# Two dense layers: the gated second bias as one rounded product of three stacked terms, made two steps later

### Which function is being tuned?

```python
def _L0_ffn_ref(x, Wg, W1, b1, W2, b2):
    ...
    probs = jax.nn.softmax(xm @ Wg, axis=-1)
    top_p, top_i = jax.lax.top_k(probs, TOPK)
    gates = jnp.zeros((T, E), dtype=probs.dtype).at[jnp.arange(T)[:, None], top_i].set(top_p)
    h = jax.nn.gelu(jnp.einsum('td,edh->teh', xm, W1) + b1[None])
    y = jnp.einsum('teh,eho->teo', h, W2) + b2[None]
    out = jnp.einsum('te,teo->to', gates, y)

def _L2_ffn_ref(x, rw, rb, w1, b1, w2, b2):
    ...
    leaf_probs = _leaf_probs(flat_x, rw, rb)
    h = jnp.einsum('nd,edh->neh', flat_x, w1) + b1[None]
    h = jax.nn.gelu(h, approximate=False)
    y = jnp.einsum('neh,ehd->ned', h, w2) + b2[None]
    out = jnp.einsum('ned,ne->nd', y, leaf_probs)
```

### What was edited?

The seed becomes one product of rounded (fp32r) operands over 72 rows. The rows 0 to 7, 32 to 39 and 64 to 71 hold the three terms: high gates by high bias, high gates by low bias, low gates by high bias; the rows between are zero. b2 is loaded three times, GpSimd clears the tile, rounds it and subtracts for the low part. VectorE copies the gates into three places; they are transposed together, rounded and, for the third term, subtracted. TensorE makes the seed at the end of step 5 instead of step 3, and VectorE adds it there. The second product of step 4 no longer waits for this sum. For that, steps 4 to 7 are unrolled on TensorE and VectorE in these two layers, and the loop has one pass fewer. The tile of zeros that opens two banks early in the kernel is now a view of one that VectorE clears.

```diff
--- before.py
+++ after.py
@@ -31,6 +31,8 @@
 BRIDGE = {"l0g": 0, "l0f": 11, "l1g": 12, "l1f": 35, "l2g": 20, "l2f": 23, "l3g": 11, "l3f": 3}
 BRIDGE_L3G_OUT = (15, 21)
 HOT_GROUP = 4
+SEED_ROWS = 72
+SEED_AT = 5
 HOTS_AHEAD = 5
 COUNTS_AHEAD = 6
 AHEAD = 2
@@ -79,12 +81,15 @@
         return self.g0 + 2 * (s - 1) if s <= self.n else self.g0 + 2 * self.n - 1
 
     def loops(self):
-        return (self.n - 4) // 4
-
-
-L0F = Pipe("l0f", G_L0F, 16, 2, 0, 1, ACT.Gelu_apprx_tanh, biased=0, widened=0, rounded=2, routed=0)
-L2F = Pipe("l2f", G_L2F, 32, 4, 16, 1 + 8 + 1, ACT.Gelu, biased=16, widened=16 - WIDE_SLOTS, rounded=2, routed=0)
-L3F = Pipe("l3f", G_L3F, 18, 2, 16 + 32, 1 + 8 + 1 + 16, ACT.Silu, lead=2)
+        return (self.n - 4) // 4 - (0 if self.lead else 1)
+
+    def first_looped(self):
+        return 4 if self.lead else 8
+
+
+L0F = Pipe("l0f", G_L0F, 16, 2, 0, 0, ACT.Gelu_apprx_tanh, biased=0, widened=0, rounded=2, routed=0)
+L2F = Pipe("l2f", G_L2F, 32, 4, 16, 8, ACT.Gelu, biased=16, widened=16 - WIDE_SLOTS, rounded=2, routed=0)
+L3F = Pipe("l3f", G_L3F, 18, 2, 16 + 32, 8 + 16, ACT.Silu, lead=2)
 COL_HALVES = [slice(0, D // 2), slice(D // 2, D)]
 
 
@@ -164,7 +169,8 @@
         scratch = sb("scratch", [P, 4 * D])
         affine = sb("affine", [P, 4, D])
         side = sb("side", [P, KC, 256])
-        b2 = sb("b2", [33, D])
+        b2 = sb("b2", [SEED_ROWS, D])
+        b2_hl = sb("b2_hl", [SEED_ROWS, D], F32R)
         brow = sb("brow", [65, D])
         ones = sb("ones", [65, P])
         sel_all = sb("sel_all", [P, E8, P], F32R)
@@ -194,6 +200,8 @@
         ab = sb("ab", [P, 2])
         gates = sb("gates", [P, 16])
         gT = sb("gT", [E8, P])
+        gates3 = sb("gates3", [P, 3, 32])
+        gT3 = sb("gT3", [SEED_ROWS, P], F32R)
         row = sb("row", [P, 8, E8])
         st = sb("st", [P, 6])
         mv = sb("mv", [P, 2])
@@ -202,7 +210,7 @@
         half = sb("half", [16, 2])
         warm = sb("warm", [P, 1])
         sel_cols = sb("sel_cols", [P, E8])
-        opener = sb("opener", [1, D], mybir.dt.bfloat16)
+        opener = bias_hl[0:1, 0:D // 2].bitcast(mybir.dt.bfloat16)
 
         src_hot = raw[:, RAW_SLOTS - 2].rearrange("p c n -> p (c n)").rearrange("p (k n) -> p k n", n=P)
         dst_hot = raw[:, RAW_SLOTS - 1].rearrange("p c n -> p (c n)").rearrange("p (k n) -> p k n", n=P)
@@ -288,7 +296,9 @@
                         small(l2g_raw[top:top + E8, :], A["L2_gnn_bl"].rearrange("e l n -> (e l) n"), "bl_in")
                     small(wg0[:], A["L0_ffn_Wg"], "wg0_in")
                 if g == 5:
-                    small(b2[0:E8, :], A["L0_ffn_b2"], "b2_l0")
+                    sp.wait_ge(sm("b2_zero"), 1)
+                    for top in (0, 32, 64):
+                        small(b2[top:top + E8, :], A["L0_ffn_b2"], "b2_l0")
                 if g == RAW_SLOTS - 2:
                     sp.wait_ge(sm("weighed"), EC)
                     sp.wait_ge(sm("counted"), EC)
@@ -350,7 +360,17 @@
             link(pool.memset(mhalf[:], -0.5))
             pool.iota(iota_t[:], pattern=[[1, P]], base=0, channel_multiplier=0,
                       allow_small_or_imprecise_dtypes=True).then_inc(sm("consts"), 1)
-            pool.memset(opener[:], 0.0).then_inc(sm("opener"), 1)
+            pool.memset(b2[:], 0.0).then_inc(sm("b2_zero"), 1)
+            pool.memset(gates3[:], 0.0).then_inc(sm("gates3_zero"), 1)
+
+            def split_b2(loaded):
+
+                pool.wait_ge(sm(loaded), 48)
+                link(pool.tensor_copy(b2_hl[:], b2[:]))
+                rows = slice(32, 32 + E8)
+                pool.tensor_tensor(b2_hl[rows, :], b2[rows, :], b2_hl[rows, :].bitcast(F32), ALU.subtract).then_inc(
+                    sm("b2_split"), 1)
+                pool.wait_ge(sm("b2_split"), 1 if loaded == "b2_l0" else 2)
 
             def inv_std(tag):
 
@@ -370,6 +390,7 @@
                                     pattern=[[0, 1]], channel_multiplier=1))
             pool.affine_select(out=half[:, 1:2], in_=half[:, 1:2], compare_op=ALU.is_gt, fill=-1.0, base=8,
                                pattern=[[0, 1]], channel_multiplier=-1).then_inc(sm("half"), 1)
+            split_b2("b2_l0")
 
             def widen(pipe, s):
 
@@ -383,6 +404,8 @@
                                          channels=P).then_inc(widened, 1)
 
             for tag in NORMED[1:]:
+                if tag == "l2f":
+                    split_b2("b2_l2")
                 inv_std(tag)
                 pipe = {"l0f": L0F, "l2f": L2F}.get(tag)
                 if pipe is not None:
@@ -489,7 +512,7 @@
 
                 for s in range(4):
                     step(s)
-                loops = pipe.loops() - (1 if pipe.biased is not None else 0)
+                loops = (pipe.n - 4) // 4 - (1 if pipe.biased is not None else 0)
                 with act.Fori(0, loops) as it:
                     for s in range(4, 8):
                         step(s, it)
@@ -584,7 +607,8 @@
             act.wait_ge(small_done, 2)
             for e in range(4, E8):
                 small(l2_bias_row(e), A["L2_ffn_b1"][e:e + 1, :], "l2_bias_in")
-            small(b2[0:E8, :], A["L2_ffn_b2"], "b2_l2")
+            for top in (0, 32, 64):
+                small(b2[top:top + E8, :], A["L2_ffn_b2"], "b2_l2")
             round_x("l2g", True)
             round_turned("l2g_xagg", y[0], aggT_hi[:, 0], "l2g_xagghi")
             def round_agg(s):
@@ -768,10 +792,16 @@
                 pe.wait_ge(sm("gates"), nth("gates", tag))
                 pe.transpose(ms[0:n, 0:P], gates[:, 0:n], ident[:]).then_inc(sm("gT"), 1)
 
+            def turn_gates3(tag):
+                pe.wait_ge(sm("gates"), nth("gates", tag))
+                pe.transpose(ms[0:SEED_ROWS, 0:P], gates3[:].rearrange("p a n -> p (a n)")[:, 0:SEED_ROWS],
+                             ident[:]).then_inc(sm("gT"), 1)
+
             def seed(tag, dst):
 
                 pe.wait_ge(sm("gTs"), nth("gTs", tag))
-                return pe.matmul(dst, gT[:], b2[0:E8, :], start=True, stop=True)
+                pe.wait_ge(sm("b2_split"), nth("seed", tag))
+                return pe.matmul(dst, gT3[:], b2_hl[:], start=True, stop=True)
 
             def pipeline(pipe, router, seeded, between=None):
                 def step(s, it=None):
@@ -796,7 +826,7 @@
                     if s == 0 and not pipe.lead and pipe is not L0F:
                         router()
                     if s == 3 and seeded:
-                        turn_gates(pipe.tag, E8)
+                        turn_gates3(pipe.tag)
                     if 1 <= s <= pipe.n:
                         if s - 1 < pipe.lead:
                             pe.wait_ge(sm("shared_ready"), s)
@@ -816,16 +846,17 @@
                         else:
                             product(g, y[((s - 2) // 2) % 2][:], hT_hi[:, s % 2], hT_lo[:, s % 2],
                                     s % 2 == 0, s % 2 == 1, it, low=(hT_lo_ready, at(pipe.turned + s - 1, 4, it)))
-                    if s == 3 and seeded:
+                    if s == SEED_AT and it is None and seeded:
                         seed(pipe.tag, wt[0][:]).then_inc(sm("seed"), 1)
                     if between is not None and it is None:
                         between(s)
-                for s in range(4):
+                first = pipe.first_looped()
+                for s in range(first):
                     step(s)
                 with pe.Fori(0, pipe.loops()) as it:
-                    for s in range(4, 8):
+                    for s in range(first, first + 4):
                         step(s, it)
-                for s in range(4 + 4 * pipe.loops(), pipe.n + 2):
+                for s in range(first + 4 * pipe.loops(), pipe.n + 2):
                     step(s)
 
             pe.wait_ge(sm("consts"), 1)
@@ -861,9 +892,9 @@
             pe.wait_ge(sm("l0g_x12s"), 2)
             pe.matmul(ms[:, 0:P], h[:, 0, 0:P], h[:, 0, P:2 * P], start=True, stop=True).then_inc(sm("l0g_sim"), 1)
             weighted_edges(range(HOTS_AHEAD, EC))
-            pe.wait_ge(sm("opener"), 1)
+            pe.wait_ge(sm("bias_zero"), 1)
             for bank_ap in pre:
-                pe.matmul(bank_ap[:], opener[0:1, 0:P], opener[0:1, :], start=True, stop=True).then_inc(
+                pe.matmul(bank_ap[:], opener[:, 0:P], opener[:, :], start=True, stop=True).then_inc(
                     sm("pre_opened"), 1)
             counted_edges(range(COUNTS_AHEAD))
             pe.wait_ge(sm("l0g_a"), 1)
@@ -1082,7 +1113,7 @@
             last.then_inc(sm("l3g_f1"), 1)
             pe.wait_ge(sm("l3g_f1s"), 1)
             for bank_ap, cols in zip((y[0], pre[0]), COL_HALVES):
-                pe.matmul(bank_ap[:, 0:D // 2], fT[:], b2[:, cols], start=True, stop=True).then_inc(sm("l3g_f2"), 1)
+                pe.matmul(bank_ap[:, 0:D // 2], fT[:], b2[0:33, cols], start=True, stop=True).then_inc(sm("l3g_f2"), 1)
 
             keep_clock(BRIDGE_L3G_OUT[0])
             pe.wait_ge(sm("var"), nth("var", "l3g_out"))
```

(30 more changed lines are left out.)

### What did one profiled run look like?

The page is one execution under the profiler, slowest core; times in us unless marked ns, Lnnn a source line. Parts: engine busy times, 40 slices in busy tenths (PEclk is TensorE's granted clock), DMA queues, the critical chain, the costliest instruction groups (busy, mean ns, idle before and its releaser), DMA issues.

```text
span 553.4 us, 8558 instructions
## 1 busy us (share of the span) xinstructions
PE 539.3 (97%) x2812; PEld 447.5 (81%) x2812; DVE 499.2 (90%) x488; ACT 425.4 (77%) x442; POOL 98.8 (18%) x69
## 2 busy tenths in 40 slices
PE   7999999999899999999999999999999999999998
PEld 6787888888788887788888888888967778888887
DVE  5899999988788888999999999999898989989996
ACT  6687888874387879788888888888845297887883
POOL 2053340000000003344353354310000000000000
PEclk9999999999999999999999999999999999999999
DMA  7989999995269886889999999999990469999910
GB/s 296 410 311 425 419 400 359 359 343 210 82 245 347 313 310 229 330 327 343 360 355 348 364 355 339 364 364 338 339 369 40 163 256 389 340 371 349 338 73 20
DMA packets 27546, 170.08 MB, mean 307 GB/s; under 512 B 4777, under 2 KB 5162, under 8 KB 7547
## 3 DMA queue, kind: packets, MB, share of 16 engines
q1 hardware_dynamic: 25986, 166.72, 79.1%
q10 hardware_dynamic: 1536, 3.04, 2.0%
HBM read 169.49 MB, written 0.26 MB: 307 GB/s over the span
## 4 chain that ended last, share of the span: by engine, by line
PE 73%; issue 11%; DVE 9%; ACT 2%; POOL 0%; DVEq 0%; ACTq 0%; POOLq 0%
PE pre L711 30%; PE y L711 29%; PE tp L737 5%; DVE w_lo L1169 4%; PE pre L729 2%; PE y L729 2%; DVE w_lo L1176 1%; ACT w_hi L414 1%; PE tp L744 1%; PE wt L751 0%; PE wt L774 0%; PE pre L1056 0%; PE ms L764 0%; PE pre L933 0%; POOL rstd L358 0%
## 5 line engine op out<-in xcount | busy, mean ns | idle before, releaser
L1169 DVE TENSOR_TENSOR w_lo<-raw,w_hi 128x2048 fp32r<-128x2048 f32 x145 | 340.4, 2372 | 24.9 <-ACT w_hi L414 24.0
L414 ACT ACTIVATE w_hi<-raw 128x2048 fp32r<-128x2048 f32 x152 | 287.8, 1916 | 0.0
L487 ACT ACTIVATE hT_hi<-tp 128x512 fp32r<-128x512 f32 x66 | 39.5, 599 | 54.3 <-PE tp L737 54.2
L711 PE MATMUL pre<-w_hi,x_hi 128*128 128x512 f32 x292 | 79.3, 393 | 1.2 <-ACT x_hi L427 1.1
L711 PE MATMUL pre<-w_lo,x_hi 128*128 128x512 f32 x292 | 78.6, 391 | 0.3 <-DVE w_lo L1169 0.3
L711 PE MATMUL pre<-w_hi,x_lo 128*128 128x512 f32 x292 | 78.3, 390 | 0.0
L711 PE MATMUL y<-w_hi,hT_hi 128*128 128x512 f32 x252 | 73.9, 415 | 0.0
L711 PE MATMUL y<-w_lo,hT_hi 128*128 128x512 f32 x252 | 68.1, 392 | 0.0
L711 PE MATMUL y<-w_hi,hT_lo 128*128 128x512 f32 x252 | 67.7, 390 | 0.0
L711 PEld LDWEIGHTS pre<-w_hi,x_hi 128*128 128x128 f32 x292 | 54.0, 188 | 14.5 <-issue 3.0
L711 PEld LDWEIGHTS pre<-w_lo,x_hi 128*128 128x128 f32 x292 | 54.5, 188 | 12.5 <-DVE w_lo L1169 1.0
(11 more groups left out here) (340 smaller groups left out, 510.2 us busy)
## 6 DMA issues: line engine op xcount, KB each, us to landing
raw<-in_chunks SPq DMA_DIRECT2D x156, 1024.0 KB, 5.1
bias_wide<-in_L_ffn_b SPq DMA_DIRECT2D x4, 256.0 KB, 11.8
bias_wide<-in_L_ffn_b ACTq DMA_DIRECT2D x4, 256.0 KB, 6.2
side<-in_L_gnn_emb ACTq DMA_DIRECT2D x1, 512.0 KB, 6.4
affine<-in_L_ffn_W SPq DMA_DIRECT2D x1, 512.0 KB, 5.7
side<-in_L_ffn_W SPq DMA_DIRECT2D x1, 512.0 KB, 11.2
affine<-in_L_gnn_ln_g ACTq DMA_DIRECT2D x2, 256.0 KB, 5.8
affine<-in_L_gnn_ln_b ACTq DMA_DIRECT2D x2, 256.0 KB, 7.7
```

The lines of the kernel that those rows point to most:

```text
L414: act.activation(w_hi[:, g % SPLIT_SLOTS], raw[:, g % RAW_SLOTS], ACT.Copy).then_inc(w_hi_ready, 4)
L487: act.activation(hT_hi[:, (s - 1) % 2], tp[:].rearrange("p (c n) -> p c n", n=P), ACT.Copy).then_inc(hT_hi_ready, 1)
L711: last = pe.matmul(dst, xs[:, k], ws[:, k], start=start and i == 0, stop=stop and i == len(passes) - 1, skip_group_check=seeded)
L1169: dve.tensor_tensor(w_lo[:, i], raw[:, g % RAW_SLOTS], w_hi[:, i].bitcast(F32), ALU.subtract).then_inc(w_lo_ready, 4)
```

### How long did it take before?

| | us |
|---|---|
| median of three runs | 555.47 |
| the three runs | 557.02, 555.47, 554.96 |
| profiled execution, span from its first to its last instruction | 553.4 |
| TensorE matmul busy | 539.3 (97%) |
| VectorE busy | 499.2 (90%) |
| ScalarE busy | 425.4 (77%) |
| GpSimd busy | 98.8 (18%) |

### What happened to the run time?

Change in run time: +0.72%.

The changed kernel takes 560.63 us (median of eight runs, 559.74 to 562.58), the kernel before 557.05 us beside it (eight runs, 554.96 to 559.15). The ratio is 1.0072, 95% interval 1.0052 to 1.0092: slower by 0.7%. By the ratio that is 4.0 us; the two medians lie 3.6 us apart.

What follows compares the result with a forecast made beforehand. TensorE was taken to set the pace around the seed in both dense layers, as long as VectorE keeps up. Saving 1.85 us and paying 0.2 us gave about -1.6 us, 0.3%: 553.8 us, range 552.0 to 556.3.

Steps and rivals of the forecast that it cites:

- the 9.77 us of idle time ahead of the first layer's 1/std: First dense layer, GpSimd: its split of the bias rows has this idle time; no cost was added for it.
- The way to the other side: GpSimd's bias rows delay the first layer's 1/std or slow VectorE: 2.5 us more, about 556.4 us; slower by over 0.5%: 0.15.
- The gain of the two seeds: TensorE, both dense layers: one-pass seeds and no wait for gates save 1.04 and 0.81 us, together 1.85 us.
- 0.33 was allowed: TensorE, each new seed: a quarter of a group, 0.23 us, plus 0.1 us for weight load and change of shape.
- the reading of 1.37 and 1.14: TensorE, first and second layer: cost in us of the old seed and its wait for the gate copy.
- VectorE's added work: A copy and a subtraction, some 0.6 us a layer, covered by the queue of split chunks; at most 0.2 us paid.
- The unrolled steps: Four unrolled steps on TensorE and VectorE, counted as zero cost.
- Contention: Part of the strongest way to the other side: GpSimd slows VectorE while it splits the first layer's bias rows.

### Why was the prediction wrong?

**The outcome and its cause.** The kernel became 0.7% slower (ratio 1.0072, 1.0052 to 1.0092; 560.63 us) where 553.8 us was forecast. Of the 6.8 us between the two times, 1.6 are the starting point: three runs gave 555.47 us for the old kernel, eight gave 557.05. The rest is the change. Main cause: GpSimd's split of the bias rows into a high and a low part stands ahead of its 1/std for the first dense layer's normalisation and cannot start before its load lands at about 24 us; 1/std then starts at 26.07 us instead of 22.15, TensorE idles, and its next matmuls run at half clock. With nothing changed but the place of that load, moved to the start of ScalarE's queue, the kernel took 554.89 us, ratio 0.9959 to the old kernel. And the old kernel, given only the wait and GpSimd's two operations ahead of 1/std, took 562.33 us, ratio 1.0082; in its profiled execution 4.7 us were lost at this place and 2.0 us at another, in a wait for ScalarE.

**The step that failed** is the one that put GpSimd's split of the bias rows into the 9.77 us of idle time ahead of the first layer's 1/std, at no cost. The idle time is real, from 12.4 to 22.2 us, but it lies before the split's input has landed. The load is issued behind five weight chunks of 1 MB and 1 MB of broadcast bias, and x and the embeddings (0.75 MB) share the DMA engines. By the old kernel's windows the DMA engines moved 252 GB/s over the first 10 us, 2.5 MB, and 404 GB/s from there; the other 4.25 MB take 10.5 us at that rate, so an estimate worked out from these rows puts the landing past 20.5 us, where 1/std is due at 22. The trace has GpSimd waiting 11.74 us for it and starting the split at 24.05 us. The Trainium skill (DMA: Bandwidth & Descriptors, "Queues, rings and completion order") says that each DMA engine takes the descriptors of a ring in order; the landing agrees: 24 us behind the chunks, and before 12.3 us from ScalarE's queue, where only x and the embeddings stood ahead.

**The way to the other side was named but priced too low.** The prediction's strongest way to the other side was that GpSimd still waits for or works on the bias rows when the variance arrives, at 2.5 us and 556.4 us. The delay of 1/std is 3.9 us in the profiled pair of old and changed kernel (26.07 against 22.15) and 2.4 us against an execution of the old kernel where the graph layer ended later (23.71). What was missing is the term behind it: TensorE ran out of the 11 filling transposes that keep it busy during this wait, stood idle for 4.08 us, and was granted 0.51 of its clock from 27 to 37 us, which made the next five groups of matmuls take 8.56 us instead of 5.05, 3.5 us more. With 43 transposes in place of 11 the clock stayed at 1.00 and the kernel took 558.18 us, 2.4 us less than with 11, though 1/std was as late.

**The sum as it came out**, against that execution with 1/std at 23.71 us (the old kernel with only a wait for the load added, which cost it nothing there): the first product starts 28.39 - 25.78 = 2.6 us later, the half clock adds 3.5, the two new seeds give back 2.3, and the 1/std of the second gated dense layer, which starts 0.65 us behind the variance's start instead of 0.23, adds 0.4: +4.2 us. The ratio of 1.0072 is 4.0 us. The spans of these two executions differ by 4.7; the other 0.5 us arises ahead of the last graph layer, where TensorE waited 1.45 us for ScalarE's rounding of x instead of 0.84.

**The gain of the two seeds (gates times second bias) was right in kind and forecast too low.** Forecast 1.04 + 0.81 = 1.85 us, measured 1.3 + 1.0 = 2.3 between the two profiled kernels. The second is 1.0 us in every kernel with the change; the first varies, 1.1 us where the rows were loaded early and 0.5 us with 43 filling transposes, where a wait for VectorE stands in the same stretch. The new seed takes 0.23 to 0.24 us of TensorE's order where 0.33 was allowed, and behind the old seed the next group of matmuls also took 1.03 us, 0.1 more than behind the new one, which the reading of 1.37 and 1.14 left out.

**VectorE's added work stayed within the 0.2 us allowed in this kernel.** Its copy into three places takes 0.18 us, the rounding and the subtraction 0.28 and 0.29 us, and its waits ahead of the splits fell from 24.9 to 21.8 us, while TensorE's idle time ahead of the first products' low-weights groups was 0.0 us. With 43 filling transposes, where the clock stayed full, TensorE did wait once for a split, 0.50 us at 43.96 us; whether the added work made that wait was not tested. The unrolled steps cost nothing that shows: with them, and the load early, the kernel is 0.4% faster than the old one.

**Contention is a side effect, not the cause.** With the split moved behind 1/std the time was 555.68 us, ratio 0.9992 (0.9965 to 1.0018): most of the loss gone, though three of ten runs still took 559.1 to 559.6 us. In the profiled execution, one of the fast ones, GpSimd's 1.27 us subtraction ran beside two VectorE splits of weights that took 1.1 us longer than in the old kernel, and TensorE waited 1.24 us for them.

**What stays open:** why 1/std of the second gated dense layer starts 0.4 us later in all four profiled kernels with the change, although the bias rows were split 50 us before it. Why TensorE waits longer for ScalarE ahead of the last graph layer in some executions: 0.30, 0.84 and 1.68 us in kernels without the change's seeds, 0.35 to 1.45 with them. And why the first graph layer takes 1.5 us longer in some executions.

### What carries over to other kernels?

Idle time on an engine is room for new work only from the moment when the work's input has landed. For work put into an engine's order ahead of a serial step, ask when its load lands, by what its queue holds ahead of it, and compare that with when the serial step's input comes. And where filling work on TensorE is cut to fit a wait, a longer wait can cost twice, as it did here: 2.6 us of later start, and 3.5 us for the matmuls at half clock behind it.

### What did the runs show of the hardware?

- An idle gap of 4.08 us on TensorE, after 11 transposes, was followed by the lower clock (0.51 on average from 27 to 37 us); a gap of 2.35 us at the same place was followed by it too, 0.66 over the same window. Gaps of 0.45 us, in the kernel before, and of 1.24 us, with the split behind 1/std, were not.
- Ahead of the last graph layer, a wait of 1.45 us was followed by the full clock (1.00 from 408 to 418 us) in one kernel, and one of 1.68 us by 0.83 over the same window in another.
- GpSimd's subtraction on 8 rows x 512 takes 1.25 to 1.27 us ahead of the first dense layer, its rounding copy 0.60 on 8 rows and 0.61 on 72. Later in the kernel the same two took 1.28 to 1.29 and, on 72 rows, 0.75 to 0.93 us.
- A VectorE split of weights beside GpSimd's subtraction took 1.1 us longer (2.93 against 1.82 us for two). In the run where the subtraction fell into the graph layer (12.96 to 14.23 us), the three small VectorE operations beside it took 0.29 us each, as elsewhere.
- In some executions the matmuls between 7 and 11.6 us take 1.3 to 1.7 times as long (16 products in 2.72 instead of 2.05 us, four in 1.06 instead of 0.61) while the records show the granted clock at 1.00.
